# Query and key products from f32r parts, and a rearranged part ahead of the loop, in an attention and expert block

**Profiler page.** The page is one execution under the profiler, slowest core; times in us unless marked ns, Lnnn a source line. Parts: engine busy times, 40 slices in busy tenths (PEclk is TensorE's granted clock), DMA queues, the critical chain, the costliest instruction groups (busy, mean ns, idle before and its releaser), DMA issues.

```text
span 2245.1 us, 47093 instructions
## 1 busy us (share of the span) xinstructions
PE 2057.6 (92%) x13206; PEld 1270.0 (57%) x13206; DVE 1678.7 (75%) x2765; ACT 1476.4 (66%) x3375; POOL 1210.9 (54%) x1399
## 2 busy tenths in 40 slices
PE   6899999998999999989999999898999995599888
PEld 2555555555555555655555656565656553366666
DVE  6778787877777878777778787777787872677776
ACT  3677777776767777767777777676776770256554
POOL 1567676766666767666667676666676761000000
PEclk9999999999999999999999999999999997699999
DMA  8577777777777777776777677767676775000000
GB/s 298 139 177 185 175 174 174 177 183 186 178 184 174 172 172 183 178 195 169 187 171 181 164 192 178 192 164 191 164 188 164 192 178 167 0 6 0 5 5 5
DMA packets 152000, 346.06 MB, mean 154 GB/s; under 512 B 38584, under 2 KB 60088, under 8 KB 150720
## 3 DMA queue, kind: packets, MB, share of 16 engines
q1 hardware_dynamic: 151872, 344.92, 62.0%
HBM read 60.34 MB, written 9.70 MB: 31 GB/s over the span
## 4 chain that ended last, share of the span: by engine, by line
PE 59%; DVE 14%; issue 10%; SPq 9%; ACT 4%; DMA 2%; POOL 1%; DVEq 1%; POOLq 0%; ACTq 0%
PE SB L973 15%; PE PVB L986 11%; SPq L317 7%; PE PJ L918 7%; PE PJ L1087 7%; PE SB L1078 4%; DVE MIN L731 4%; PE PJ L922 4%; PE OAC L995 3%; PE PJ L944 3%; PE PJ L936 3%; ACT PR L555 2%; ACT PR L545 2%; DVE Y L715 2%; DVE Z L715 1%
## 5 line engine op out<-in xcount | busy, mean ns | idle before, releaser
L545 ACT ACTIVATE PR<-SB,MIN 128x512 f32<-128x512 f32 x1024 | 695.3, 687 | 462.4 <-DVE MIN L731 461.5
L731 DVE TENSOR_REDUCE MIN<-SB 128x2 f32<-128x1024 f32 x512 | 622.5, 1216 | 314.4 <-PE SB L973 311.7
L426 POOL TENSOR_SCALAR PR<-PR,RC 128x512 f32<-128x512 f32 x770 | 523.7, 693 | 480.7 <-DVE RC L736 480.5
L748 DVE STREAM_TRANSPOSE TR<-PR 128x1024 f32<-128x1024 f32 x514 | 629.7, 1225 | 46.5 <-DMA PT<-TR 34.7
L986 PE MATMUL PVB<-PT,VV 128*64 128x256 f32 x4160 | 510.5, 388 | 24.2 <-DMA PT<-TR 24.1
L986 PEld LDWEIGHTS PVB<-PT,VV 128*64 128x64 f32 x4160 | 280.9, 137 | 231.5 <-issue 122.8
L973 PE MATMUL SB<-KH,QH 64*128 64x512 f32 x1024 | 255.6, 496 | 47.5 <-ACT PR L545 45.9
L918 PE MATMUL PJ<-HTC,WQKV 128*128 128x512 f32 x516 | 257.1, 621 | 13.2 <-DVE F L753 12.4
L973 PEld LDWEIGHTS SB<-KH,QH 64*128 64x128 f32 x1024 | 95.4, 183 | 284.1 <-ACT PR L545 142.5
L570 ACT ACTIVATE PT<-SB,TR 128x512 f32<-128x512 f32 x144 | 101.6, 705 | 163.5 <-PE SB L1078 152.8
L545 ACT ACTIVATION_READ_ACCUMULATOR PR<-SB,MIN 128x1 f32 x1024 | 206.4, 202 | 0.0
(11 more groups left out here) (116 smaller groups left out, 2521.6 us busy)
## 6 DMA issues: line engine op xcount, KB each, us to landing
PT<-TR SPq DMA_DIRECT2D x2064, 128.0 KB, 2.4
KR<-keys_of_positions SPq DMA_DIRECT2D x131, 256.0 KB, 2.7
keys_of_positions<-PT SPq DMA_DIRECT2D x8, 1024.0 KB, 5.6
Y<-H SPq DMA_DIRECT2D x16, 256.0 KB, 2.7
WQKV<-in SPq DMA_DIRECT2D x5, 768.0 KB, 7.6
WQKV<-in SPq DMA_DIRECT2D x5, 576.0 KB, 5.3
TR<-in SPq DMA_DIRECT2D x11, 256.0 KB, 5.4
WO<-in SPq DMA_DIRECT2D x5, 512.0 KB, 5.5
```

Of the source, the lines that this page charges most:

```text
L426: last = nc.gpsimd.tensor_scalar(pr, pr, RC[:, n % 4, h:h + 1], 1.0, ALU.mult, ALU.mult)
L545: nc.scalar.activation(PR[:, n % 4, h, :], SB[n % 2][:, h * 512:h * 512 + 512], ACT.Exp, bias=MIN[:, n % 4, h:h + 1], scale=-1.0, accum_ou ...
L731: v.tensor_reduce(MIN[:, n % 4, :], SB[n % 2][:, :].rearrange("p (h s) -> p h s", h=2), AX_X, ALU.min).then_inc(min_ok, 1)
L748: v.transpose(TR[:, p % 2, :, :, q, :].rearrange("p j a r -> p a j r"), PR[:, n % 4, :, :].rearrange("p h (k j r) -> p (h k) j r", k=KT, r ...
```

**Starting point.**

| what | value |
|---|---|
| median of 3 runs | 2253.91 us |
| time of the profiled execution | 2246.93 us |
| its span | 2245.1 us |
| mean granted TensorE clock | 0.974 |

**Computes.**

```python
h = _layernorm(x) * (1 + ca) + sa
for i in range(4):                                # layers
    q, k, val = split(h @ W_qkv[i])               # each [4, 512, 16 heads, 64]
    kr = (r @ W_r[i]).reshape(s_len, H, DH)       # keys of the positions
    AC = einsum('bqhd,bkhd->bhqk', q + u, k)
    BD = einsum('bqhd,khd->bhqk', q + v, kr)
    prob = softmax((AC + BD) / sqrt(64))
    vec = einsum('bhqk,bkhd->bqhd', prob, val)
    h = layer_norm(h + vec @ W_o[i]) * ln1_g[i] + ln1_b[i]
    ff = relu(h @ W_ff1[i] + b_ff1[i]) @ W_ff2[i] + b_ff2[i]
    h = layer_norm(ff) * ln2_g[i] + ln2_b[i]
x = x + ga * h
h = _layernorm(x) * (1 + cb) + sb
x = x + gb * (sum over experts of w[e] * (selu(h @ wi[e] + bi[e]) @ wo[e] + bo[e]))   # top 2 of 8, w from a gate
```

**Patch.** The query and key products no longer multiply f32 weights by f32 input. The input of the next item is also written as an f32r copy (HTS, high) by ScalarE, and GpSimd makes the rest (low). The weights are split the same way: the next layer's weights come in four quarters, one for each item, into the buffer F, GpSimd makes both parts, and DMA stores them to DRAM, from where the next layer's load takes them. One product is then three f32r matmuls, high by high, high weights by low input, low weights by high input, summed in PSUM; the first item's first products stay f32. To make room, X, WM and CB share memory with other buffers, and X and WM are loaded again behind the loop. The sums "f2" come ahead of the value product in their steps. The normalisation in the loop uses another VectorE operation of the same content. Ahead of the loop, the first layer's position weights have a load of their own, the table of terms is made after 22 of the 32 kr products and its parts are stored while the rest run, the first key and query products come after 25, the clearing of buffers is shared between GpSimd and VectorE and put earlier, and GpSimd normalises three of the four sequences. Behind the loop, adding the attention branch is put into the last feed-forward.

```diff
+    C_AT, K_AT = 22, 25
+
+
     FINISH = {0: 10, 1: 10, 2: 10, 3: 12, 4: 23, 7: 26, 5: 26, 6: 27, 8: 28}
     AFFINE = {0: 15, 1: 15, 2: 31, 3: 31}
     RSTD_AT = {11: 0, 27: 1}
-    FIRST, FIRST_ON = places([("kr", i) for i in range(L * PAIRS)] + [("c", 0), ("k", 0), ("q", 0), ("v", 0)], 0)
+    SPLIT_AT, LOW_H_AT = 9, 26
+    QUARTER = HD // B
+    KRS_AT = [("kr", i) for i in range(L * PAIRS)]
+    FIRST, FIRST_ON = places(KRS_AT[:C_AT] + [("c", 0)] + KRS_AT[C_AT:K_AT] + [("k", 0), ("q", 0)] + KRS_AT[K_AT:] + [("v", 0)], 0)
...
-        X = sb("X", [P, NT * D])
-
         H = sb("H", [P, (B + 1) * KT * D])
         HTC = sb("HTC", [P, S])
+        HTS = sb("HTS", [P, 2, S], F32R)
         MOD = sb("MOD", [P, B, 3 * D])
         CT = sb("CT", [P, B])
         CE = sb("CE", [P, B])
-        CB = sb("CB", [P, B, P])
-        WM = sb("WM", [P, 6 * D])
-        WQKV = sb("WQKV", [P, QKV])
+        WQK = sb("WQK", [P, 2, 2, HD], F32R)
+        WV = sb("WV", [P, HD])
...
+        X = VV[:, :, :, :].rearrange("p a b c -> p (a b c)")
+        WM = KR[:, :, :].rearrange("p a b -> p (a b)")[:, 0:6 * D]
+        CB = KS[:, :].rearrange("p (b n) -> p b n", b=B)
...
+        RAW = F[:, 0, :].rearrange("p (t n) -> p t n", t=2)
+        PARTS = F[:, 1:3, :].bitcast(F32R)
+
+
+        RAW0 = tr1[:, S:S + 2 * HD].rearrange("p (t n) -> p t n", t=2)
...
+        parts_d = nc.dram_tensor("weight_parts", [L, 2, P, 2, HD], F32).ap()
...
+        def sums_first(n):
+
+            return any(key[0] == "f2" for key in FILLS_AT[n])
...
-            sp.dma_start(WM[:, :], wmod_d).then_inc(ld_c, 16)
-            sp.dma_start(X[:, :].rearrange("p (t d) -> p t d", d=D), xt).then_inc(ld_x, 16)
+            sp.dma_start(WM, wmod_d).then_inc(ld_c, 16)
+            sp.dma_start(RT, rt_d).then_inc(ld_rt, 16)
+            sp.dma_start(WR[:, 0, :], wr_d[0]).then_inc(ld_r[0], 16)
+
+            def load_x():
+                sp.dma_start(X.rearrange("p (t d) -> p t d", d=D), xt).then_inc(ld_x, 16)
+
+            load_x()
 
             w_parts = (0, P), (P, 5 * P), (5 * P, HD)
 
             def load_w(l, i):
                 n, m = w_parts[i]
-                sp.dma_start(WQKV[:, :].rearrange("p (t n) -> p t n", t=3)[:, :, n:m],
-                             wqkv_d[l].rearrange("d (t n) -> d t n", t=3)[:, :, n:m]).then_inc(ld_w[i], 16)
+                for part in range(2):
+                    sp.dma_start(WQK[:, part, :, n:m].bitcast(F32), parts_d[l, part, :, :, n:m]).then_inc(ld_w[i], 16)
+                sp.dma_start(WV[:, n:m], wqkv_d[l][:, 2 * HD + n:2 * HD + m]).then_inc(ld_w[i], 16)
...
+            sp.dma_start(WR[:, 1:L, :], wr_d[1:L].rearrange("l d n -> d l n")).then_inc(ld_r[1], 16)
             sp.dma_start(U[:, :], u_d).then_inc(ld_k, 16)
             sp.dma_start(UV, uv_d.rearrange("a n -> (a n)").partition_broadcast(P).rearrange("p (a n) -> p a n", a=2)
                          ).then_inc(ld_k, 16)
-            for i in range(3):
-                load_w(0, i)
+            sp.dma_start(RAW0, wqkv_d[0][:, 0:2 * HD].rearrange("d (t n) -> d t n", t=2)).then_inc(ld_raw0, 16)
+            sp.dma_start(WV[:, :], wqkv_d[0][:, 2 * HD:3 * HD]).then_inc(ld_raw0, 16)
...
+                if l == 2:
+                    _, k, m = FIRST["c", 0]
+                    sp.wait_ge(bank_in[k], m + 1)
+                    for n, term in enumerate((TERM_HIGH, TERM_LOW)):
+                        sp.dma_start(terms_d.rearrange("l p (h t) s -> t (l p h) s", t=2)[n], term.bitcast(F32)).then_inc(c_out, 16)
...
-            _, k, m = FIRST["c", 0]
-            sp.wait_ge(bank_in[k], m + 1)
-            _, k, m = FIRST["c", 0]
-            sp.wait_ge(bank_in[k], m + 1)
-            for n, term in enumerate((TERM_HIGH, TERM_LOW)):
-                sp.dma_start(terms_d.rearrange("l p (h t) s -> t (l p h) s", t=2)[n], term.bitcast(F32)).then_inc(c_out, 16)
...
+            def load_raw(nl, it, b):
+                cols = bass.ts(b, QUARTER)
+                sp.dma_start(RAW, wqkv_d[nl][:, 0:2 * HD].rearrange("d (t n) -> d t n", t=2)[:, :, cols]).then_inc(ld_raw, 16)
+
+            def store_parts(nl, it, b):
+                cols = bass.ts(b, QUARTER)
+                wait_alone(sp, lo_ok, it + 1)
+                for part in range(2):
+                    sp.dma_start(parts_d[nl, part][:, :, cols],
+                                 F[:, 1 + part, :].rearrange("p (t n) -> p t n", t=2)).then_inc(st_w, 16)
...
+                    if p == 0:
+                        load_raw(next_l, it, b)
+                    if p == 3:
+                        store_parts(next_l, it, b)
...
+                wait_alone(sp, st_w, (it + (i > 0)) * 32)
                 load_w(l, i)
...
+            sp.wait_ge(ks_ok, ITEMS * PAIRS + 1)
+            sp.dma_start(WM, wmod_d).then_inc(ld_c, 16)
+            sp.wait_ge(pv_ok, ITEMS * PAIRS + 3)
+            load_x()
...
-            nc.gpsimd.memset(tr1[:, S:], 0.0)
+            nc.gpsimd.memset(tr1[:, S + 2 * HD:], 0.0)
+            nc.gpsimd.memset(PR[:, 2:4, :, :].rearrange("p a b c -> p (a b c)"), 0.0)
+            nc.gpsimd.memset(CRP[:, :, :].rearrange("p a b -> p (a b)").bitcast(F32), 0.0)
+            nc.gpsimd.memset(H[:, B * S:(B + 1) * S], 0.0)
+            nc.gpsimd.memset(ONE[:, :].bitcast(F32), 0.0).then_inc(zero_ok, 1)
...
+            def split(it):
+                wait_alone(pool, ld_raw, it * 16 + 16)
+                nc.gpsimd.tensor_copy(PARTS[:, 0, :], F[:, 0, :]).then_inc(hi_ok, 1)
+                wait_alone(pool, hi_ok, it + 1)
+                nc.gpsimd.tensor_tensor(PARTS[:, 1, :], F[:, 0, :], PARTS[:, 0, :].bitcast(F32), ALU.subtract).then_inc(lo_ok, 1)
+
+            def low_h(signal, value):
+                wait_alone(pool, signal, value)
+                nc.gpsimd.tensor_tensor(HTS[:, 1, :], HTC[:, :], HTS[:, 0, :].bitcast(F32), ALU.subtract).then_inc(hl_ok, 1)
+
             rstd(1, NT)
+            pool.wait_ge(rstd_ok, 1)
+            pool.wait_ge(ca_ok, 1)
+
+            def rows(b, i):
+                return MOD[:, b, i * D:(i + 1) * D].unsqueeze(1).to_broadcast([P, KT, D])
+
+            hs = [H[:, b * S:(b + 1) * S].rearrange("p (t d) -> p t d", d=D) for b in range(B)]
+            for t in range(KT, NT):
+                last = nc.gpsimd.tensor_scalar(H[:, t * D:(t + 1) * D], X[:, t * D:(t + 1) * D], MV[:, t, 0:1], RS[:, t:t + 1],
+                                               ALU.subtract, ALU.mult)
+            last.then_inc(hx_ok, 1)
+            pool.wait_ge(hx_ok, 1)
+            for b in range(1, B):
+                last = nc.gpsimd.tensor_tensor(hs[b], hs[b], rows(b, 1), ALU.mult)
+            last.then_inc(hx_ok, 1)
+            pool.wait_ge(hx_ok, 2)
+            for b in range(1, B):
+                last = nc.gpsimd.tensor_tensor(hs[b], hs[b], rows(b, 0), ALU.add)
+            last.then_inc(h2_ok, 1)
+            pool.wait_ge(norm_ok, 1)
+            pool.wait_ge(ld_raw0, 32)
+            nc.gpsimd.tensor_copy(WQK[:, 0], RAW0).then_inc(wh_ok, 1)
+            low_h(hh_ok, 1)
...
+                    if n == SPLIT_AT:
+                        split(it)
+                    if n == LOW_H_AT:
+                        _, k, m = BODY["h", 0]
+                        low_h(bank_in[k], on_bank[k] + m)
...
-                    nc.scalar.copy(HTC[:, :], bank[:, :]).then_inc(bank_in[k], 1)
+                    nc.scalar.copy(HTC[:, :], bank[:, :])
+                    nc.scalar.copy(HTS[:, 0, :], bank[:, :]).then_inc(bank_in[k], 1)
...
+                if key == ("k", 0):
+                    act.wait_ge(htc_ok, 1)
+                    nc.scalar.copy(HTS[:, 0, :], HTC[:, :]).then_inc(hh_ok, 1)
+                if key == ("v", 0):
+                    act.wait_ge(wl_ok, 1)
...
+                        if key == ("f1", 0):
+                            wait_alone(act, st_w, stores)
...
+            v.memset(SUM[:, :, :], 1.0)
+            v.memset(MIN[:, :, :], 0.0)
+            v.memset(RC[:, :, :], 0.0)
+            v.memset(OAC[:, :], 0.0)
...
-            dve.wait_ge(ld_k, 32)
-            link(v.tensor_tensor(UV[:, 1, :], UV[:, 1, :], UV[:, 0, :], ALU.subtract))
-            link(v.tensor_scalar(UV[:, 1, :], UV[:, 1, :], -QS, None, ALU.mult))
-            dve.wait_ge(ld_r, 16)
-            for l in range(L):
-                link(v.tensor_tensor(WRV, WR[:, l, :], UV[:, 1, :], ALU.mult))
-                link(v.tensor_reduce(WC[:, l, :], WRV.rearrange("p (h e) -> p h e", e=DH), AX_X, ALU.add))
-            v.tensor_copy(UV[:, 0, 0:1], UV[:, 1, 0:1]).then_inc(wc_ok, 1)
-            dve.wait_ge(ld_x, 16)
-            modulated(1, link)
-            dve.wait_ge(tr_ok, 1)
-            v.tensor_copy(HTC[:, :], PVB[:, :]).then_inc(htc_ok, 1)
-            v.memset(H[:, B * S:(B + 1) * S], 0.0)
-
-            v.memset(PR[:, :, :, :].rearrange("p a b c -> p (a b c)"), 0.0)
-            v.memset(SUM[:, :, :], 1.0)
-            v.memset(MIN[:, :, :], 0.0)
```

(141 more changed lines are left out.)

2 lines of the change are left out of this document (removed).

**Predicted.** The prediction took TensorE as nearest to the bound in the loop, though not alone, since it waits for ScalarE's exponentials. Its sum was 2254 - 37 + 8 - 15 - 10 = 2200 us, between 2160 and 2240.

**Outcome.** The kernel now needs 1.4% more time.

The changed kernel takes 2284.27 us, the median of 4 runs (2281.94 to 2287.51), beside 2255.65 us for the kernel before in the same comparison. The ratio is 1.0141, with a 95% interval of 1.0096 to 1.0186. It is slower, where faster was forecast. The time lies outside the range of 2160 to 2240 us.

What follows compares the result with a forecast made beforehand.

Steps and rivals of the forecast that it cites:

- TensorE is the engine nearest to the bound in the loop: In the loop: TensorE busy in 9 tenths of nearly every slice, an item of about 111 us mostly its matmuls' sum.
- Three f32r products instead of an f32 one save 0.29 us, 74 us in all, of which half arrives: Query and key products in the loop: 0.99 us becomes about 0.70, for 256 products; 37 us expected to arrive.
- Added work on GpSimd, ScalarE and DMA costs 8 us: Per item, 3.2 us more on GpSimd and one more ScalarE copy, some five per cent more DMA bytes: 8 us lost.
- The new normalisation takes 280 ns instead of 766: VectorE's normalisation in the loop: 8 per item save 3.9 us; a quarter counted, 15 us in all.
- 10 us are gained ahead of the loop: Before the first scores at 68.10 us: earlier clearing, storing and position weights gain about 10 us, against GpSimd's first split.
- Nothing changes behind the loop: Behind the loop: no difference expected.
- The way to the other side: In every item GpSimd's work and the store delay the probabilities: 51 us lost, 10 gained, 2295 us; slower given 0.05.

**Why the forecast of a faster kernel was wrong.**

**The main cause.** The change put 32 more instructions into TensorE's loop (1590 instead of 1558), which moved the loop's end from instruction 1747 to 1780 of its program. TensorE then stood still 5.7 to 7.8 us, waiting for its own instructions, at 10 of the 15 returns to the loop's start. The queue q8, which fetches instructions, carried 101 packets of 256 instructions instead of 11, 9 more for each standstill, and the third of the nine ended 1.3 to 1.6 us before TensorE went on, every time. The forecast had no term for this, and that is the step that failed: it added up durations of work and left out whether the loop's instructions are there at the return. With nothing changed but 70 idle instructions ahead of the loop, the changed kernel took 2236.84 us instead of 2284.27, and q8 carried 11 packets. With 34 idle instructions in the loop and nothing else of the change, the kernel before took 2290.98 us with 7 standstills and 74 packets; with 70 more ahead of the loop, 2243.67 us and 11 packets. So the standstills cost at least 47.4 us of the changed kernel (2284.27 - 2236.84); the idle instructions that remove them put the first scores off by 2.3 us. The loss of 28.6 us is that, less 11.0 us that the kernel before loses at its own place (2255.65 against 2244.67 us with 70 idle instructions ahead of its loop), less 7.8 us that the rest of the change gives (2244.67 - 2236.84). The 11.0 us are the roughest of these: the kernel before took between 2251 and 2268 us in the median of its runs at different times.

**TensorE is the engine nearest to the bound in the loop.** Right, but less than was made of it. A third or fourth item of a layer, without a standstill at its end, took 109.8 us before and 109.3 us after, although TensorE was busy 2.5 us less in it (106.56 against 104.02 us). So the sum of the matmuls alone doesn't set the item. Over the whole loop not even that is left: with 70 idle instructions ahead of both loops, the first 15 items took 1674.6 us before and 1674.7 us after, in one profiled execution each. The items at which layers 2 to 4 begin took 115.6 to 115.8 us instead of 113.5 to 114.6, and in them TensorE waits up to 2.7 us at a time for blocks that DMA moves, 1.9 us before; what makes these waits longer wasn't tried. That a ring through VectorE and ScalarE does is argued from the waits for the exponentials, which grew from 49.2 to 57.6 us when a delay by GpSimd was taken away, and wasn't tried by itself.

**Three f32r products instead of an f32 one save 0.29 us, 74 us in all, of which half arrives.** The mechanism was right and the size off. The saving is 0.16 us: two f32 products take 1.91 us from their start to the next scores' start and not 1.98, and six f32r matmuls take 1.59 us and not 1.40, since the first behind the scores starts 0.34 us ahead of the next and the change to the next scores takes 0.32 us, where 0.23 us was taken for all. That makes 0.16 times 256, 41 us. Of it half arrived, as forecast, but 21 us and not 37: the changed kernel with 70 idle instructions ahead of its loop took 2258.07 us with f32 products put back, 21.2 us more than with f32r.

**Added work on GpSimd, ScalarE and DMA costs 8 us.** Too low. The changed kernel with f32 products and the 70 idle instructions has all the added work and none of the saving. It took 2258.07 us, where the kernel before with 70 idle instructions took 2244.67 us, and its first scores came at 58.4 us instead of 68.4 us; the loop and what follows thus lost 13.4 + 10.0 = 23 us. That is the price of all in the change but the f32r products, the new normalisation and the new order of the sums "f2" included. The largest named part is GpSimd's split of the next weights at step 9: it puts off the low part of the queries, and TensorE waits 0.3 to 1.55 us ahead of the scores of step 12 in all 16 items, 20.8 us in all. Put at step 7 the split costs about 7 us less (2230.16 instead of 2236.84 us); the rest of that wait turned into waiting for ScalarE.

**The new normalisation takes 280 ns instead of 766.** Wrong, and the 15 us of the sum that rested on it have no ground. Over the whole launch the new operation takes 726 and 676 ns a piece, the old one 686 and 624. That it is a long one for 128 elements doesn't say what it would take in another form; the 280 ns were those of another operation. The old operation wasn't put back by itself, so its worth in the launch wasn't measured.

**10 us are gained ahead of the loop.** Right: the first scores start at 56.96 us instead of 68.10, 11.1 us earlier; with 70 idle instructions ahead of both loops 9.2 us earlier (59.24 instead of 68.44).

**Nothing changes behind the loop.** About right. From the start of the last scores in the loop to the end it is 395.1 us (2285.7 - 1890.6) instead of 399.0 (2245.1 - 1846.1), and with 70 idle instructions 397.9 instead of 395.7.

**The way to the other side.** The forecast had it as GpSimd's added work putting off the probabilities, 2295 us. That its time was near the measured one is chance, its cause was not the one: all that was added costs some 23 us in the loop and behind it, and f32r pays 21 of them back. Without the standstills the change is worth 2244.67 - 2236.84 = 7.8 us, 0.3%, about the gain ahead of the loop. The kernel before with 34 idle instructions in its loop and 70 ahead of it, measured beside the changed kernel with 70, took 2243.67 us, 6.8 us more. The 11 packets of q8 on the page before fit the length of the program (about 2870 instructions, 11.2 packets), so that none of it seems to have been fetched twice. That this is a condition, which a longer loop can lose, was not read from them.

**What to carry to other kernels.**

When a change adds instructions to a long loop, count them, and look at the instruction queues on the page: packets that grow with the number of iterations, and idle time ended by "issue" at the first instruction of the loop, are fetches. Some idle instructions ahead of the loop are a cheap test and a cheap remedy: here 70 of them gained 47 us of 2284, the 2.3 us by which they put off the first scores already taken off. Compare variants only once that is out of the way, since a kernel whose runs spread by 50 us may itself stand at the edge, and the next edit is then judged by where it moved the loop and not by what it does.

**What the runs showed of the hardware that wasn't expected.**

- A loop of 1558 to 1592 instructions on TensorE is or isn't fetched again depending on where it starts. Starting at 189 or 190, it stood still 10 times with its end at 1780, 7 times at 1781, 5 times and once at 1748, and not at all at 1747 (one profiled execution of each). Starting at 259 or 260, with its end at 1817 to 1851, it never did. The Trainium skill, page "Runtime: NRT & Kernel Launch", section "Instruction fetch mechanics", gives a buffer of 2048 instructions in blocks of 256. If one block is fetched ahead, a loop spread over 7 blocks stays and one over 8 doesn't. This is argued and not shown: counted from the program's first instruction in steps of 256, all these loops lie over 7 blocks, and the reading needs a boundary between instruction 190 and 212 instead, which no run here located.
- The standstills come in whole units: 10, 7, 5 and 1 of them go with 90, 63, 45 and 9 packets on q8 above the 11 of the program itself. Three of the nine come in at the return and the third ends 1.2 to 1.6 us before TensorE goes on, in all 23 standstills of four kernels. The same section calls the cost of crossing a block mostly hidden; the six further fetches of such an item agree, without a standstill, but the return itself cost 5.3 to 7.8 us of standing still.
- A standstill costs TensorE more than its idle time, because the granted clock was 0.50 after it (978 to 983 us in the stretch shown), and the launch less, because TensorE idles 1.2 us at a return anyway and later waits shrink: 65.2 us of idle time and 47 us of launch for ten.
- What stays open: why not every return misses (5 of 15 did not), and why more did with the added work at the same place (5 against 1 with the loop's end at 1748). One execution of each was profiled. The fetches' times are in the traces and show that a return without a standstill has no fetch at all; what starts the first of the nine, around the branch or shortly before it, isn't settled by them.
